# A state-space stage whose B rows are spread over the partitions by TensorE instead of by DMA

## What was changed

B is projected twice, into two halves. Each half holds its 64 B rows two times, stacked in 128 partitions: ACT copies the bank to an f32r tile (`bq`), and DVE replaces the lower copy by what the rounding lost (`low_b`). For each step PE multiplies a selector matrix by this tile, one f32r pass for each of the two states, which puts the B rows on all 128 partitions of PSUM banks 4 and 5 (`spread_b`), where `times_b` reads them; dt*x moves from PSUM to SBUF. The selectors (2 MB) are copied within DRAM at the start and loaded into tiles of the expert layers when the stage begins. The DRAM round trip of B is gone. C is loaded with one transfer of 512 KB over 128 partitions a pair; for this the channels of a tile are permuted on the host, so that neighbouring partitions belong to different heads. All projections behind the first ones use bank 7 alone, and y lies in bank 6.

```diff
+        bq = xnh
+        sel_at = [t[:, r, k, m * P:(m + 1) * P] for t in (xnl,) for r in range(RING) for k in range(KT) for m in range(SEQ // P)]
+        sel_at += [t[:, r, m * P:(m + 1) * P] for t in (iwh, iwl) for r in range(RING) for m in range(SEQ // P)]
+        assert len(sel_at) == 2 * NST
...
-                    at[2] = ("B", b + 1)
+                    at[2], at[3] = ("B0", b + 1), ("B1", b + 1)
...
-        BANK = {job: (6, 7, 4, 5)[m % 4] if m < len(PREFIX) else 6 + m % 2 for m, job in enumerate(ORDER)}
-        TAKEN_BY_ACT = [job for job in ORDER if job[0] in ("B", "x", "dt_in", "dt", "C", "conv", "z")]
+        BANK = {job: (7, 4, 5, 6, 7, 4, 5, 6, 4, 7)[m] if m < len(PREFIX) else 7 for m, job in enumerate(ORDER)}
+        TAKEN_BY_ACT = [job for job in ORDER if job[0] in ("B0", "B1", "x", "dt_in", "dt", "C", "conv", "z")]
         NTH = {job: i + 1 for i, job in enumerate(TAKEN_BY_ACT)}
-        Y_BANK, DTX_BANK = 4, 5
+        B_BANK, Y_BANK = 4, 6
...
-                def store_b(b):
-                    sp.wait_ge(proj_taken, NTH["B", b])
-                    sp.dma_start(b_rows[b], brow).then_inc(b_stored, 16)
...
-                        if j == 0:
-                            sp.wait_ge(b_stored, 16 * (b + 1))
-                    if q >= BSLOTS:
-                        sp.wait_ge(bx_done, q - BSLOTS + 1)
-                    sp.sem_inc(past_sp, 1)
-                    for h in range(2):
-                        row = (2 * j + h) * NST + 2 * p
-                        src = b_rows[b, row:row + 2, :].rearrange("n s -> (n s)").unsqueeze(0)
-                        sp.dma_start(bb[64 * h:64 * h + 64, r, :, :].rearrange("p n s -> p (n s)"),
-                                     src.broadcast_to([64, 2 * SEQ])).then_inc(bb_in[r], 16)
                     if q >= BSLOTS:
                         sp.wait_ge(hc_done, q - BSLOTS + 1)
                     sp.sem_inc(past_sp, 1)
-                    for h in range(HPT):
-                        row = h * NST + 2 * p
-                        src = c_rows[J, row:row + 2, :].rearrange("n s -> (n s)").unsqueeze(0)
-                        sp.dma_start(cb[HD * h:HD * (h + 1), r, :, :].rearrange("p n s -> p (n s)"),
-                                     src.broadcast_to([HD, 2 * SEQ])).then_inc(cb_in[r], 16)
-
-                store_b(0)
+                    src = c_rows[J].rearrange("(h n) s -> h n s", n=NST)[:, 2 * p:2 * p + 2, :]
+                    src = src.rearrange("h n s -> h (n s)").unsqueeze(0).broadcast_to([P // HPT, HPT, 2 * SEQ])
+                    sp.dma_start(cb[:, r, :, :].rearrange("p n s -> p (n s)"), src).then_inc(cb_in[r], 16)
+
+                sp.wait_ge(down_done, 2 * (tiles_before(F1A, 0) + PAIRS_OF * TILES1) + RING)
+                sp.sem_inc(past_sp, 1)
+                sel_hosts = (xnl[:, :, :, :].rearrange("p r k s -> p (r k s)"), iwh[:, :, :].rearrange("p r s -> p (r s)"),
+                             iwl[:, :, :].rearrange("p r s -> p (r s)"))
+                sp.wait_ge(sel_stored, 16)
+                for dst, lo in zip(sel_hosts, (0, NST, NST + NST // 2)):
+                    n = NST if lo == 0 else NST // 2
+                    sp.dma_start(dst.bitcast(F32), sel_rows[:, lo * P:(lo + n) * P].bitcast(F32)).then_inc(sel_loaded, 16)
...
+            sp.dma_start(sel_rows.bitcast(F32), a["sel"]).then_inc(sel_stored, 16)
...
+                    elif kind in ("B0", "B1"):
+                        pe.wait_ge(b_lo, 2 * key + int(kind[1]) + 1)
...
+                def spread_b(q):
+
+                    b, rest = divmod(q, PAIRED * JT)
+                    j, p = divmod(rest, PAIRED)
+                    pe.wait_ge(b_lo, 2 * b + j // 2 + 1)
+                    if q:
+                        pe.wait_ge(bx_done, q)
+                    for i in range(2):
+                        last = pe.matmul(ps[:, B_BANK + i, :], sel_at[(j % 2) * NST + 2 * p + i], bq[:, b % RING, j // 2, :])
+                    last.then_inc(b_spread, 1)
+
                 pe.wait_ge(ssm_loaded, 32)
                 for job in PREFIX:
                     project(*job)
+                pe.wait_ge(sel_loaded, 48)
+                pe.wait_ge(proj_taken, NTH["conv", 0])
+                spread_b(0)
                 for J in range(JB):
                     at = job_slots(J)
                     for p in range(PAIRED):
+                        if PAIRED * J + p + 1 < PAIRED * JB:
+                            spread_b(PAIRED * J + p + 1)
...
-                    if kind == "B":
-                        if key:
-                            act.wait_ge(b_stored, 16 * key)
-                        dst = brow
+                    if kind in ("B0", "B1"):
+                        if key >= RING:
+                            act.wait_ge(b_spread, PAIRED * JT * (key - 1))
+                        dst = bq[:, key % RING, int(kind[1]), :]
...
-                            keep("x" if j == 2 else "B", b + 1)
-                        if p == 4 and j == 2 and after:
-                            keep("dt_in", b + 1)
+                            keep("x" if j == 2 else "B0", b + 1)
+                        if p == 4 and j >= 2 and after:
+                            keep("dt_in" if j == 2 else "B1", b + 1)
...
-                    dve.tensor_tensor(ps[:, DTX_BANK, :], dt[:, N % RING, :], xact[:, N % RING, :], ALU.mult).then_inc(dtx_done, 1)
+                    dve.tensor_tensor(dtx, dt[:, N % RING, :], xact[:, N % RING, :], ALU.mult).then_inc(dtx_done, 1)
 
                 def times_b(q):
 
                     r = q % BSLOTS
                     if q % PAIRED == 0:
                         dve.wait_ge(dtx_done, q // PAIRED + 1)
-                    dve.wait_ge(bb_in[r], 32 * (q // BSLOTS + 1))
+                    dve.wait_ge(b_spread, q + 1)
                     if q >= BSLOTS:
                         dve.wait_ge(scanned, q - BSLOTS + 1)
-                    dve.tensor_tensor(bx[:, r, :, :], ps[:, DTX_BANK, :].unsqueeze(1).broadcast_to([P, 2, SEQ]), bb[:, r, :, :],
-                                      ALU.mult).then_inc(bx_done, 1)
+                    dve.tensor_tensor(bx[:, r, :, :], dtx.unsqueeze(1).broadcast_to([P, 2, SEQ]),
+                                      ps[:, B_BANK:B_BANK + 2, :], ALU.mult).then_inc(bx_done, 1)
...
+                def low_b(b, half):
+
+                    dve.wait_ge(proj_taken, NTH[f"B{half}", b])
+                    rows = bq[P // 2:P, b % RING, half, :]
+                    dve.tensor_tensor(rows, ps[P // 2:P, BANK[f"B{half}", b], :], rows, ALU.subtract).then_inc(b_lo, 1)
+
                 centre_one(0)
+                low_b(0, 0)
+                low_b(0, 1)
                 times_x(0)
                 times_b(0)
                 for J in range(JB):
...
                             add_out(b - 1, p - 3)
                         if p == 3 and j == 1 and b + 1 < NBATCH:
                             centre_one(b + 1)
+                        if j == 3 and b + 1 < NBATCH and p in (3, 4):
+                            low_b(b + 1, p - 3)
...
+    by_tile = np.arange(di).reshape(jt, 2, heads // 2, nst)
+    chan = by_tile.transpose(0, 3, 2, 1).reshape(-1)
+    z, cw = z[chan], cw[by_tile.transpose(0, 2, 1, 3).reshape(-1)]
...
+    sel = np.zeros((2, P // 2, 2, nst, P), np.float32)
+    for half in range(2):
+        for n in range(nst):
+            for g in range(2):
+                sel[:, half * 2 * nst + g * nst + n, half, n, g::2] = 1.0
...
+        "w_in": two(np.concatenate([z, xw, bw[:P // 2], bw[:P // 2], bw[P // 2:], bw[P // 2:], cw]).T),
+        "sel": sel.reshape(P, -1),
```

More of the change, by code:

```diff
@@ L55, in macaron_kernel @@
     JT = DI // P
-    OZ, OX, OB, OC = 0, DI, DI + DXB, DI + 2 * DXB
+    OZ, OX, OB, OC = 0, DI, DI + DXB, DI + 3 * DXB
     WIN = OC + DI
@@ L120, in macaron_kernel @@
         tiny = sb("tiny", [P, 2])
-        ARENA = 48 * SEQ
+        ARENA = 43 * SEQ
         arena = sb("arena", [P, ARENA])
-        b_rows = nc.dram_tensor("b_rows", (NBATCH, P, SEQ), F32, kind="Internal").ap()
+        sel_rows = nc.dram_tensor("sel_rows", (P, 2 * NST * P), F32R, kind="Internal").ap()
         c_rows = nc.dram_tensor("c_rows", (NBATCH * JT, P, SEQ), F32, kind="Internal").ap()
@@ L164, in macaron_kernel @@
         sp_l, o = region(o, SEQ)
-        brow, crow = sq[:, 1, 0, :], sq[:, 1, 1, :]
+        crow = sq[:, 1, 1, :]
         xnb, o = region(o, RING, KT, SEQ)
@@ L170, in macaron_kernel @@
         yz, o = region(o, JT, SEQ)
-        bb, o = region(o, BSLOTS, 2, SEQ)
+        dtx, o = region(o, SEQ)
         cb, o = region(o, BSLOTS, 2, SEQ)
         assert o <= ARENA
+        bq = xnh
+        sel_at = [t[:, r, k, m * P:(m + 1) * P] for t in (xnl,) for r in range(RING) for k in range(KT) for m in range(SEQ // P)]
+        sel_at += [t[:, r, m * P:(m + 1) * P] for t in (iwh, iwl) for r in range(RING) for m in range(SEQ // P)]
+        assert len(sel_at) == 2 * NST
         xn_all = xn[:, :, :, :].rearrange("p r k s -> p (r k s)")
```

(41 more changed lines are left out.)

## What the kernel has to compute

```python
def _L1_attn_ref(hidden_states, ...):
    zxbc = hidden_states @ in_proj_w.T          # z 512, x 128, B 128, C 512 columns
    dt = softplus(hidden_states @ dt_in_proj_w.T @ dt_proj_w.T + dt_proj_b)
    xact = silu(causal_conv(repeat(x, 4)) + conv_b)      # 512 channels = 32 heads of 16
    Bh = repeat(B, 4)                           # 32 heads x 16 states
    Ch = C.reshape(b, l, 32, 16)
    def step(h, inp):                           # h: 32 heads x 16 channels x 16 states
        xt, dtt, Bt, Ct = inp
        dA = exp(dtt[..., None] * A)
        h = h * dA + (dtt * xt)[..., None] * Bt[:, :, None, :]
        return h, einsum('bhpn,bhn->bhp', h, Ct)
    y = (scan(step) + D * xact) * silu(z)
    return y @ out_proj_w.T
```

## Baseline

| | before |
|---|---|
| median of 3 runs | 3088.69 us (3087.63 to 3093.06) |
| the profiled execution | 3093.87 us, span 3091.8 us |
| PE, DVE, ACT, POOL busy over the span | 87%, 51%, 39%, 28% |
| granted PE clock, mean over the span | 0.921 of full speed |
| DMA moved | 326.32 MB, 106 GB/s on average |

### One profiled run, no edit

How to read it: one execution, slowest core, us unless ns; L and a number is a source line. 1 busy time by engine, 2 the same in 40 slices (tenths; PEclk the granted TensorE clock), 3 DMA queues, 4 the chain that set the end, 5 groups by cost and what they waited for, 6 DMA issues and landing times. The chain is left out here.

```text
span 3091.8 us, 34366 instructions
## 1 busy us (share of the span) xinstructions
PE 2684.7 (87%) x10992; PEld 1905.7 (62%) x10992; DVE 1568.4 (51%) x2331; ACT 1196.2 (39%) x2122; POOL 866.1 (28%) x588
## 2 busy tenths in 40 slices
PE   7989899999898979998999566666676689998998
PEld 5867477778586858886888222222222268876887
DVE  3444456556444444444444366666666544444444
ACT  3333333334333333333333454554544233333333
POOL 1313000000031313331333255554554413331332
PEclk8989899999898989998999788888887789998999
DMA  4323000000132423342434499898998824333333
GB/s 137 107 72 95 1 1 0 0 0 0 43 113 66 113 58 113 108 117 64 115 111 114 104 201 202 201 201 199 199 202 197 159 75 116 110 96 87 112 114 100
DMA packets 120730, 326.32 MB, mean 106 GB/s; under 512 B 31712, under 2 KB 33632, under 8 KB 120496
## 3 DMA queue, kind: packets, MB, share of 16 engines
q1 hardware_dynamic: 120624, 325.21, 42.6%
HBM read 312.35 MB, written 8.55 MB: 104 GB/s over the span
## 5 line engine op out<-in xcount | busy, mean ns | idle before, releaser
L612 PE MATMUL ps<-xnh,wslot 128*128 128x512 f32 x3008 | 1020.7, 401 | 49.4 <-ACT arena L905 49.4
L527 POOL TENSOR_TENSOR arena<-arena 128x512 f32<-128x512 f32 x376 | 484.1, 1288 | 1562.3 <-issue 565.6
L612 PEld LDWEIGHTS ps<-xnh,wslot 128*128 128x128 f32 x3008 | 583.8, 194 | 179.7 <-ACT arena L905 31.2
L1214 DVE TENSOR_TENSOR iwl<-arena,iwh 128x512 fp32r<-128x512 f32 x376 | 260.3, 692 | 824.1 <-ACT iwh L910 824.1
L910 ACT ACTIVATE iwh<-arena 128x512 fp32r<-128x512 f32 x376 | 237.6, 632 | 1015.6 <-POOL arena L527 1000.7
L612 PE MATMUL ps<-xnl,wslot 128*128 128x512 f32 x1504 | 601.2, 400 | 0.0
L673 PE MATMUL ps<-iwh,wslot 128*128 128x512 f32 x1504 | 534.3, 397 | 12.9 <-DVE iwl L1214 12.5
L844 PE MATMUL ps<-arena,ident 128*128 128x512 f32 x512 | 316.3, 752 | 205.5 <-POOL arena L572 205.1
L572 POOL TENSOR_TENSOR arena<-arena 128x1024 f32<-128x1024 f32 x128 | 305.7, 2389 | 353.2 <-DVE arena L1326 334.7
L844 PEld LDWEIGHTS ps<-arena,ident 128*128 128x128 f32 x512 | 108.7, 229 | 400.7 <-POOL arena L572 301.8
L673 PEld LDWEIGHTS ps<-iwh,wslot 128*128 128x128 f32 x1504 | 283.8, 189 | 101.0 <-DVE iwl L1214 36.9
(11 more groups left out here) (147 smaller groups left out, 2341.9 us busy)
## 6 DMA issues: line engine op xcount, KB each, us to landing
arena<-route_t SPq DMA_DIRECT2D x328, 256.0 KB, 3.9
wraw<-in_rec SPq DMA_DIRECT2D x188, 384.0 KB, 3.5
arena<-b_rows SPq DMA_DIRECT2D x256, 256.0 KB, 4.4
arena<-c_rows SPq DMA_DIRECT2D x1024, 64.0 KB, 3.6
c_rows<-sq SPq DMA_DIRECT2D x16, 256.0 KB, 3.3
arena<-route_t SPq DMA_DIRECT2D x8, 448.0 KB, 3.7
arena<-route_t SPq DMA_DIRECT2D x8, 384.0 KB, 3.4
arena<-route_t SPq DMA_DIRECT2D x8, 320.0 KB, 5.4
```

The lines of the kernel that those rows point to most:

```text
L527: pool.tensor_tensor(iw[:, c, :], prod[:, c, :], wbc[:, r, c, :], ALU.mult).then_inc(weighted, 1)
L612: last = pe.matmul(bank, w, v, start=start and n == 0, stop=stop and n == len(pairs) - 1)
L1214: dve.tensor_tensor(iwl[:, c, :], iw[:, c, :], iwh[:, c, :], ALU.subtract).then_inc(hid_lo, 1)
```

## On the chip

The edit saved 3.2% of the run time.

| | before | after |
|---|---|---|
| median | 3088.16 us | 2989.53 us |
| ratio, 95% interval | | 0.9679, 0.9661 to 0.9696 |
| span of the profiled execution | 3091.8 us | 2991.3 us |
| first to last scan of the stage | 1753.9 to 2459.8 | 1748.8 to 2358.2 |
| last scan to the end | 632.0 us | 633.1 us |

The kernel is 99 us faster. The 100.5 us between the two spans lie in the stage: 5.1 us ahead of the first scan, 96.5 us between the first and the last, and 1.1 us are given back behind it. A pair takes 609.4 / 127 = 4.80 us instead of 5.56, a tile of eight 38.4 us instead of 44.5. The selector copy at the start costs nothing that reaches the stage: its first centring product starts at 1712.3 us, before at 1712.6.

What follows compares the result with a forecast made beforehand. The prediction took DMA to bound the stage. DVE's 29 us a tile plus losses of 4, 2 and 1 to 2 gave 37; sixteen tiles times 7.5 save 120 us: 2970 us, between 2900 and 3030.

Steps and rivals of the forecast that it cites:

- bound by DMA, 1 MB a pair at 200 GB/s: Between the stage's first and last scan, DMA sets 5.56 us a pair; C alone should need about 2.6 us.
- its sum for a tile: State-space stage: 37 us a tile instead of 44.5; sixteen tiles times 7.5 give 120 us.
- DVE's work: State-space stage: 28.7 us a tile of eight pairs, 29 with the new subtraction.
- stand at the product for z: Each tile: z waits for ScalarE's table load and conv, with total and B's spread behind it; 4 us lost.
- a lower clock: State-space stage, no place named: 1 to 2 us lost a tile through PE's lower clock.
- The 2 us expected behind C's copy: Each tile of the stage: B's spread stands behind C's copy in the shared bank, 2 us lost.
- PE's own work: State-space stage: about 28 us a tile at full clock, 33 at the granted 0.86.
- The 24 us in it for 56 passes: PE in each tile: 56 passes of f32 products, four passes taking 1.88 us, are about 24 us.
- sixteen passes of the spread: PE in each tile: sixteen single passes, by a pair that took 0.62 us, add 4 to 5 us.
- the prediction's three terms: Losses a tile: 4 us at the product for z, 2 behind C's copy, 1 to 2 through the lower clock.
- The selector copy and the second B projection: The copy at the start and the added projection may return a few us of the gain.
- The rival of the prediction: PE at half clock all stage: passes take 56 us a tile, kernel about 3270 us; called unlikely, slower 0.05.

## Looking back

### Why the prediction was right in its time and wrong in its cause

**The main cause.** The state-space stage of the kernel before was bound by its one issuing queue, not by the bytes: ten transfers a pair of states (a tile has eight pairs) took 1.09 us for B and 3.75 us for C to issue, back to back, and the queue waited for a free buffer only 7.7 us in 575. The change leaves one issue of 0.51 us a pair; the queue then waits 465 us in 585, and a pair takes 4.80 us instead of 5.56, which is 96.5 of the 100.5 us by which the span fell. Two runs show it from both sides. With the same bytes in two transfers a pair instead of ten, and nothing of B on PE, the kernel took 2961.2 us; with the same ten transfers of half the bytes (the rows of the odd states left out) it took 3078.1, beside 3087.1 to 3089.2 for the kernel before. No run issued the ten full transfers from two queues, so how close behind a limit of the DMA engines themselves lay is not shown.

**The step that failed: "bound by DMA, 1 MB a pair at 200 GB/s".** The prediction took the DMA engines' busy share of 0.91 to 0.95 and DVE's waits for B's transfer as proof that bytes were short. The waits and the rate fit a starved issuing queue as well: 1 MB each 5.1 to 5.2 us is 200 GB/s, whoever sets the pace. With large transfers the same engines moved 242 GB/s. With the removed bytes read again, unread by anyone, the share was 0.93 and the change lost only 5 us. Why the engines show 0.91 to 0.95 at only 200 GB/s in the kernel before stays open. The view that told the two apart is the queue's own waits, which the prediction didn't ask for: 7.7 us in 575 before, 376 us in 575 with the same bytes in two transfers a pair. The Trainium skill, page "DMA: Bandwidth & Descriptors", section "Issuing engines are not separate DMA queues", calls the time to initiate a DMA usually small relative to the DMA itself. For a single transfer the trace agrees, 0.42 us to issue 64 KB beside 3.6 us until it has landed; for a queue that issues one transfer after another the measurement differs, since 64 KB at the 242 GB/s reached are 0.27 us.

The forecast time still came out near, as its sum for a tile goes by what binds next, and taking B's transfers away lifts a limit of bytes and one of issuing alike. As to what bound the kernel before, that is luck.

**Right: what bounds it next.** DVE's work was put at 29 us a tile of eight pairs; it is 148.2 of 200 us, 28.5 of 38.4. The prediction said that PE, working in order, would stand at the product for z until ScalarE had taken conv from the one shared bank, with B's spread behind it, and put 4 us a tile on that and 1 to 2 on a lower clock. DVE's wait before pair 7 is 4.97 us a tile, and both lie in it, though the prediction named no place for the second: PE stands up to 4.74 us, and the product for z behind that stop took 2.9 to 3.8 us in 13 of 15 tiles, at a granted clock of 0.50 (1.2 GHz) where it took 3.78, and 1.98 us in the other two, at 1.00. That is about 1.3 us a tile for the clock (an estimate, from these durations less 1.98 us). With the product for z moved two pairs later, and ScalarE's gate with it, the kernel took 2918.8 us, 71 us less, and the wait was 0.0. The 2 us expected behind C's copy are 2.8, at pairs 4 to 6; that C's copy in particular causes them was not tested. PE's own work, put at 28 us a tile at full clock and 33 at 0.86, is 30.4 us at 0.95. The 24 us in it for 56 passes don't follow from 1.88 us for four, which give 26, and sixteen passes of the spread took 7.0 us (109.3 us of PE in 600) instead of 4 to 5; neither set the time.

**Mis-sized.** The tile came to 38.4 us instead of 37, so the gain in sixteen tiles to 97 us instead of 120. The waits for B's spread are 7.9 us a tile, as the 7 to 8 that the prediction's three terms add to. What its sum left out is DVE's wait for a finished y at the end of a tile: 26.4 us in 14 tiles, 1.9 us each, which the kernel before shows once in sixteen. 28.5, 7.9 and 1.9 make 38.3 us. Over the whole stretch the granted clock rose, from 0.87 to 0.95, as PE's idle time shrank; that it rose because of that is argued, not shown. The selector copy and the second B projection cost nothing visible: the first scan starts 5.1 us earlier.

**Which part earned it.** Taking B from the DMA does it alone: with C again in eight transfers and the channels in the old order the kernel took 2989.4 us, as with the whole change (2989.5). Merging the transfers of B and C does it alone as well, and 28 us better, at 2961.2 us. There PE keeps two banks and has no spread to make, and DVE waits 1.4 us before pair 7 instead of 5.0; that this is the whole reason is argued, as DVE waits for B's transfers instead. With z moved, B on PE comes out ahead again, 2918.8 us. The gains of the two parts don't add up, as each by itself lifts the same limit.

**The rival of the prediction**, a PE at half its clock for the whole stage, did not come about: the granted clock in the stage was 0.93 to 0.95 on average, and the half level stood only in short stretches such as those behind PE's stops.

### What to carry to other kernels

Where a stage looks bound by DMA, look at the issuing queue's waits before the bytes: a queue that hardly ever waits is the first suspect, and fewer, larger transfers over all partitions are the first thing to try, before work is moved to another engine. Half the bytes in the same number of transfers told the two limits apart here. Moving work to an in-order engine brings its other waits onto the path; place a product whose bank must first be freed where nothing urgent stands behind it. A high share of busy DMA engines is no proof of a limit: here 0.93 cost about 5 us in one kernel, and 0.40 left the time almost unchanged in another.

### What the runs showed of the hardware

In these runs the time to issue hardly depends on the bytes: the median was 0.42 us for 64 KB over 16 partitions and for 32 KB alike, 0.59 us for 256 KB over 64 partitions, and 0.51 us for 512 KB over 128. The time from issue to landing depends on the bytes and on the traffic: 3.6 us for 64 KB in the kernel before, 2.3 us for 64 KB with half as much traffic, 1.9 us for 32 KB, and 4.6 us for 512 KB in the change. The DMA share doesn't go by the bytes alone: 0.91 at 200 GB/s with ten transfers a pair, 0.89 at 242 GB/s with two. The size of the transfers by itself doesn't explain that, since with C alone eight of 64 KB and one of 512 KB a pair show nearly the same, 0.45 at 119 GB/s and 0.46 at 120 (1800 to 2300 us).
